# All 19 kept halves of the shared expert set among the expert pages, none behind the last page

### What is the reference?

```python
def _expert(x, w1, b1, w3, b3, w2, b2):
    h = jax.nn.silu((x @ w1 + b1) * (x @ w3 + b3))
    return h @ w2 + b2
...
x = _layernorm(x + recurrent_block(x))          # scan of 256 steps, state of 16
...
scores = jax.nn.softmax(xf @ gate_w.T, axis=-1)
biased = scores + gate_b
_, idx = lax.top_k(biased, K)                    # K = 2 of E = 8
w = jnp.take_along_axis(scores, idx, axis=-1)
rw = zeros((T, E)).at[arange(T)[:, None], idx].add(w)
...                                              # oe: each expert's result
y = jnp.einsum('te,ted->td', rw, oe)
z = _expert(xf, sw1, sb1, sw3, sb3, sw2, sb2)    # the shared expert
out = _layernorm(x + y + z)
```

### What was edited?

`AFTER`, the number of kept shared halves behind the last page, goes from 6 to 0. The 19 halves then stand behind pages 2, 5, ..., 56; pages 57 to 70 follow each other with nothing between them, and nothing but the last sums follows page 70. The number of units, their work and every other constant stay. The slots of all later stages follow from the order.

```diff
-    APART, FILL, AFTER, BETWEEN = 0, 0, 6, 3
+    APART, FILL, AFTER, BETWEEN = 0, 0, 0, 3
```

### What does the profiler show before the change?

One profiled execution on the slowest core, in us unless ns is written; L12 is line 12 of the kernel. 1 busy time (PEld: TensorE's weight loads), 2 busy tenths in 40 slices (PEclk: granted clock), 3 DMA queues, 4 the chain that ended last, 5 costly groups with the idle time before them and its releaser, 6 DMA issues.

```text
span 517.1 us, 11146 instructions
## 1 busy us (share of the span) xinstructions
PE 449.2 (87%) x2842; PEld 351.2 (68%) x2842; DVE 340.8 (66%) x1514; ACT 336.1 (65%) x870; POOL 308.0 (60%) x337
## 2 busy tenths in 40 slices
PE   4869999999999988778898597999999999998861
PEld 3546766666666665667887486888888887776530
DVE  5453589898898989674757833455544476667762
ACT  3655777777777775464575445777777777776553
POOL 4100004767676775575677777777667778886431
PEclk9987999999999999888998888999999999999996
DMA  3673112333333222586465665567768787831872
GB/s 110 137 233 107 51 47 75 98 94 99 94 97 93 75 77 74 161 247 188 138 176 149 184 202 164 160 198 219 207 186 236 251 265 219 246 144 30 285 277 81
DMA packets 58228, 79.81 MB, mean 154 GB/s; under 512 B 11182, under 2 KB 37803, under 8 KB 58166
## 3 DMA queue, kind: packets, MB, share of 16 engines
q1 hardware_dynamic: 48940, 61.64, 41.5%
q0 software_dynamic: 8640, 16.93, 9.2%
q10 hardware_dynamic: 586, 0.53, 0.3%
HBM read 47.85 MB, written 25.84 MB: 142 GB/s over the span
## 4 chain that ended last, share of the span: by engine, by line
PE 54%; DVE 19%; issue 7%; DMA 5%; ACT 5%; POOL 4%; SPq 3%; ACTq 1%; DVEq 0%; POOLq 0%
PE py L1288 8%; PE p L1271 7%; PE py L1289 7%; PE ph L1281 7%; PE p L1276 7%; PE pu L1343 4%; PE pt L1425 3%; DMA weights<-ys 3%; POOL ys L575 3%; PE pm L1402 2%; DVE z L1077 1%; ACT hT L657 1%; DVE x L1149 1%; PE pu L1230 1%; ACT t3b L641 1%
## 5 line engine op out<-in xcount | busy, mean ns | idle before, releaser
L575 POOL DMA_INDIRECT ys<-yp,xp x142 | 145.3, 1023 | 53.5 <-issue 38.1
L568 POOL DMA_INDIRECT xs<-x,place_i x128 | 123.9, 968 | 58.4 <-issue 23.0
L657 ACT ACTIVATE hT<-pu,bu 16x32 f32<-16x32 f32 x256 | 78.6, 307 | 59.9 <-PE pu L1343 55.9
L648 ACT ACTIVATE hid<-z 128x512 f32<-128x512 f32 x103 | 64.7, 628 | 65.9 <-DVE z L1077 64.6
L1343 PEld LDWEIGHTS pu<-hT,aT 128*66 128x66 f32 x512 | 54.2, 140 | 57.9 <-ACT hT L657 52.5
L1343 PE MATMUL pu<-hT,aT 128*66 128x32 f32 x512 | 78.8, 241 | 11.7 <-ACT hT L657 11.3
L1072 DVE SCALAR_TENSOR_TENSOR z<-p,wp,t3a 128x256 f32<-128x256 f32 x71 | 34.3, 483 | 78.1 <-ACT t3a L636 69.5
L1288 PE MATMUL py<-wp,hid 128*128 128x128 f32 x284 | 59.9, 293 | 14.6 <-DVE yp L1098 12.6
L1288 PEld LDWEIGHTS py<-wp,hid 128*128 128x128 f32 x284 | 45.6, 195 | 30.2 <-DVE yp L1098 20.8
L556 POOL TENSOR_TENSOR rstd_in<-ve_in,neghalf 128x4 f32<-128x4 f32 x16 | 16.4, 1026 | 66.3 <-DVE ve_in L794 66.3
L1289 PE MATMUL py<-wp,hid 128*128 128x128 f32 x284 | 55.8, 279 | 0.0
(11 more groups left out here) (264 smaller groups left out, 960.7 us busy)
## 6 DMA issues: line engine op xcount, KB each, us to landing
wp<-packed SPq DMA_DIRECT2D x71, 320.0 KB, 3.3
xp<-xs SPq DMA_DIRECT2D x71, 130.0 KB, 2.9
weights<-ys SPq DMA_DIRECT2D x16, 512.0 KB, 4.7
xt<-in_L_attn_x SPq DMA_DIRECT2D x16, 256.0 KB, 3.2
x<-x SPq DMA_DIRECT2D x16, 256.0 KB, 2.7
packed<-weights SPq DMA_DIRECT2D x1, 2560.0 KB, 8.6
ys<-yp,xp POOLq DMA_INDIRECT x142
yb<-x SPq DMA_DIRECT2D x16, 128.0 KB, 2.8
```

Source lines behind the costliest of these rows:

```text
L568: g.indirect_dma_start(out=xs[:, :], out_offset=bass.IndirectOffsetOnAxis(ap=place_i[b % NB][:, c, t * Q + q:t * Q + q + 1], axis=0), in_= ...
L575: g.indirect_dma_start(out=ys[:, :], out_offset=bass.IndirectOffsetOnAxis(ap=xp[j % NX][:, h, DEST:DEST + 1].bitcast(int32), axis=0), in_= ...
L648: nc.scalar.activation(hid[u % NH][:, :], z[u % 2][:, :], ACT.Silu).then_inc(hid_ready, 1)
L657: nc.scalar.activation(hT[k % 2][0:N, c], pu[k % 2][0:N, c], ACT.Tanh, bias=bu[:, 0:1]).then_inc(h_ready, 1)
```

### What were the times without the change?

| | before |
|---|---|
| time, median of three runs | 518.73 us (518.55 to 520.44) |
| the profiled execution, its own time | 518.88 us |
| its span in the profile | 517.1 us |
| TensorE matmul busy | 449.2 us, 87% |
| VectorE busy | 340.8 us, 66% |
| ScalarE busy | 336.1 us, 65% |
| GpSimd busy | 308.0 us, 60% |
| granted TensorE clock, mean | 0.959 |
| share of the chain that ended last: TensorE, VectorE | 54%, 19% |
| scatters of results (`ys<-yp,xp`, line 575) | 142, 1023 ns each |

### Faster or slower?

Run time went up by 2.3%.

| | before | after |
|---|---|---|
| time, median of ten runs each | 519.4 us (518.55 to 523.73) | 532.05 us (528.3 to 537.25) |
| ratio, with its 95% interval | | 1.0226 (1.0191 to 1.0261) |
| span of the profiled execution | 517.1 us | 528.9 us |
| TensorE matmul busy | 449.2 us | 452.8 us |
| GpSimd busy in `ys<-yp,xp` | 145.3 us | 143.3 us |

The kernel became slower: the medians are 12.65 us apart, the two profiled spans 11.8. The ratios leave out runs in a slower state of the chip (here the one of 537.25 us) and are not the quotients of the medians. The medians of the kernel before lie between 518.7 and 520.8 us in the several sets of runs, so a difference of a microsecond or two between medians of four runs says little.

A forecast was written before the change was run, and what follows sets the result against it. The prediction took TensorE to set the pace where the change acts. Its terms, 13.6 - 3 + 1 + 1 = 12.6 us at the outside, were taken as 11.8, giving 530.5 us, range 526.5 to 534.5.

The forecast's parts named there:

- the main term: Six halves set among pages 41 to 56: they delay page 70 by 6 x 2.26 = 13.6 us of TensorE's time.
- filled a wait: Behind page 70: the six halves cost nothing, filling the wait for GpSimd's last scatter, which starts 5.55 us late.
- A half among the pages: Stream of pages: each half costs 9.82 - 3 x 2.52 = 2.26 us, 13.6 us for six.
- the sixth early sum: On VectorE: it now falls wholly among pages and costs about 1 us.
- TensorE, busy for all of that time, sets the pace: Among the pages: TensorE, busy for all of 395 to 405 us at full clock, sets the pace.
- GpSimd's delay at the last page: Last page's scatter: queue builds over 14 pages instead of 32, delay 2 to 3 us instead of 5.55, gaining 3 us.
- After TensorE's idle time the first sums: After page 70: TensorE idles some 10 us, its clock falls, and the first last sums lose 1 to 2 us.
- The strongest way to the other side: Among the pages: GpSimd's two scatters per page set the pace, time stays 518.5 us; chance of within half a per cent 0.04.

### Why the prediction held, and where its reason was wrong

The prediction gave 530.5 us (526.5 to 534.5) for all six halves set among the pages, and the kernel takes 532.05 us (ratio to the kernel before 1.0226, interval 1.0191 to 1.0261). The direction and the size held; the engine that it named for the main term did not.

The main cause of the measured outcome is the place of the six halves. Behind the last page they filled a wait, as predicted: with these six left out altogether the kernel took 520.83 us beside 520.79 with them (ratio 1.0007, 0.9973 to 1.0041). That they cost nothing there holds only in sum: without them the last sums began some 2.2 us sooner, counted from the thirteenth of the 19 halves, but took 39.9 us instead of 36.9 at the lower clock. Set among the pages each of them takes its turn in a stream that has no free time: from the thirteenth half (behind page 38, the last that did not move) to the last page's result it took 104.10 us instead of 90.04, 14.06 for six. With three of the six moved it was 6.61 us, 2.2 each.

Point by point:

1. *A half among the pages costs 9.82 - 3 x 2.52 = 2.26 us, 13.6 in all.* Right in size: measured 14.06, with the sixth early sum, for which the prediction had 1 us on VectorE. The rows divide it into 13.56 for the halves, 1.26 for the early sums, which make one more pair of page turns long (3.28 and 3.02 us instead of 2.52), and 0.90 less from the last page's product to its result (3.92 us instead of 4.82); 0.14 is left. The early sums' cost shows on ScalarE, where two normalising activations of 0.86 us together stand between silu and the next bias; turns that hold only the addition on VectorE stay at 2.52 or 2.53 us.

2. *Because TensorE, busy for all of that time, sets the pace.* This is the step that was wrong. With the matmuls of the six halves narrowed to 4 columns, which took some 0.7 us of each half's 2.2 us off TensorE, the distance from half to half stayed at 9.82 us, the time was 532.4 us, and TensorE waited 0.33 us for ScalarE's silu. What fits the pitch exactly is the round trip between ScalarE and VectorE, which the profiles show. In the changed kernel, ScalarE and then VectorE over one page:

```profile
387.14 0.47 ACT L636 ACTIVATE t3a<-p,wp 128x256 f32<-128x256 f32 x1
387.63 0.47 ACT L641 ACTIVATE t3b<-ph,wp 48x256 f32<-48x256 f32 x1
388.73 0.63 ACT L648 ACTIVATE hid<-z 128x512 f32<-128x512 f32 x1 [0.63 <-DVE z L1077]
389.38 0.38 ACT L698 ACTIVATE xpT<-pt 128x256 f32<-128x256 f32 x1
389.66 0.47 ACT L636 ACTIVATE t3a<-p,wp 128x256 f32<-128x256 f32 x1
```

```profile
387.69 0.48 DVE L1072 SCALAR_TENSOR_TENSOR z<-p,wp,t3a 128x256 f32<-128x256 f32 x1 [1.28 <-ACT t3a L636]
388.13 0.48 DVE L1077 SCALAR_TENSOR_TENSOR z<-ph,wp,t3b 48x256 f32<-48x256 f32 x1
```

   Bias to product 0.55 us, second product 0.44, silu 0.60 later, the page's copy 0.65 after that, the next bias 0.28 later: 2.52 us. In a turn in which no page is transposed the copy is missing, and the turn takes 2.25. With a half behind every third page there is one such turn in four: 3 x 2.52 + 2.25 = 9.81 us. ScalarE waits 0.63 us for VectorE in each turn and VectorE 1.28 us for ScalarE. TensorE is a second limit at nearly the same length (its matmuls for one page fill 375.76 to 378.16 us, 2.40, and for another, with a short wait, 387.98 to 390.47, 2.49). With the ScalarE and VectorE work of the six halves nearly emptied and TensorE's left whole, the stretch shrank only from 9.82 to 9.54 us, and with all three emptied to 9.38. So the cost is that of a turn in the pipeline, 1.8 us even for an almost empty unit. The rows of that last kernel show TensorE waiting 0.33 us for the silu of the page ahead of the half, and ScalarE 0.39 us for the matmuls of the page behind it, which TensorE does in its fixed order: the chain runs through the whole work of the two neighbours. That this chain is all of the 1.8 us was not tried by itself.

   The Trainium skill, "Perfetto Trace Analysis", section "Identifying the Most-Contended Engine", warns that the busy share of TensorE's matmuls is a poor measure of how close a kernel is to its roofline, and takes the busy share of the weight loads in its place. From 395 to 405 us of the kernel before, the matmuls were busy for 10.00 of 10 us, and taking away part of their work changed nothing, which agrees. The weight loads were busy for 8.58 us, more than GpSimd (7.56) or ScalarE (7.30), so that share points at TensorE too: only the waits of one turn showed the round trip.

3. *GpSimd's delay at the last page falls from 5.55 us to 2 or 3.* Measured 2.26. The reason given, that the delay grows with the number of pages that stand alone (14 instead of 32), is wrong: with three halves moved, 23 pages stood alone and the delay was 6.46 us, more than with 32. In the kernel before, the delay only grew from 0.76 to 1.54 us over pages 39 to 51 and was back at 0.78 us at page 55. Then GpSimd met the early sums:

```profile
424.29 1.86 POOL L575 DMA_INDIRECT ys<-yp,xp  x1 [0.35 <-issue]
...
427.45 1.38 POOL L556 TENSOR_TENSOR rstd_out<-ve_out,neghalf 128x4 f32<-128x4 f32 x1
429.03 1.04 POOL L575 DMA_INDIRECT ys<-yp,xp  x1 [0.20 <-issue]
```

   From page 55's first scatter to page 56's it took 4.74 us instead of 2.58, because one scatter was lengthened (see the last section) and GpSimd also computes the reciprocal square root of each early sum's layer norm (line 556). The delay jumped to 3.40 us and stayed between 3.4 and 6.4 up to the last page. In the changed kernel the same pair of events stands at page 53 (427.49 to 432.24 us, 4.75), where the moved half behind it gives GpSimd time, and the delay at page 54 is 0.78 us. So the halves do let GpSimd catch up, as predicted, but that 2.26 lies in the predicted 2 to 3 us is in part luck.

4. *After TensorE's idle time the first sums lose 1 to 2 us.* The term was a little small: from the first sum to the end 39.35 us instead of 36.93, 2.4 us. TensorE had idled 10.13 us, the granted clock was 0.50 (1.2 GHz), and the second and third matmul pairs started 1.28 us apart instead of 0.64. With 70 extra matmuls before the sums the first sum ran at full clock, the clock fell again after a gap of 1.97 us, and it took 38.3 us to the end; the span fell by 1.0 us and the median by 2.1. Whether the clock accounts for all of the 2.4 us is not shown. The Trainium skill, "TensorE: Matmul & The Clock Gate", part 1, describes two levels, the lower one for an array that has been idle; the windows in which TensorE only idled show 0.50, in agreement.

5. *The strongest way to the other side: GpSimd's two scatters pace the pages, and the time stays at 518.5 us.* It did not happen: behind five of the six moved halves GpSimd waited 2.4 to 2.8 us for the next page.

6. Not in the sum: 0.9 us less from the last scatter to the first sum, and 0.5 us by an earlier start of the stream. With the terms above they give the 11.8 us between the spans.

### What carries over to other kernels?

Independent work is nearly free where the engines of its path wait for something else, here behind the last page, while the scatters drain and are read back (six halves cost some 2.2 us there, and the clock that they held gave it back); in a stream that is always waiting on itself the same work costs a full turn. An engine that reads as busy for all of a stretch is not yet its limit: add up the hand-overs of one turn (here 0.55 + 0.44 + 0.60 + 0.65 + 0.28 = 2.52 us) and see whether they fit the pitch. Before the filling work of such a wait is moved or taken away, count what it does for TensorE's clock: leaving it out made the last sums 3 us longer and ate what it gained.

### What did the runs show that was not expected?

GpSimd's scatter instructions take longer when they meet an addition of two 128x512 tiles on VectorE. In the kernel with three halves moved, GpSimd and then VectorE:

```profile
449.56 1.86 POOL L575 DMA_INDIRECT ys<-yp,xp  x1 [0.30 <-issue]
...
453.01 1.70 POOL L575 DMA_INDIRECT ys<-yp,xp  x1 [0.30 <-issue]
```

```profile
449.89 0.67 DVE L1186 TENSOR_TENSOR xt<-weights 128x512 f32<-128x512 f32 x1
...
453.18 0.67 DVE L1194 TENSOR_TENSOR xt<-xt,yb 128x512 f32<-128x512 f32 x1
```

These two scatters take 1.86 and 1.70 us instead of 0.98, and both end 0.86 us after the addition has ended (450.56 and 453.85 us). The other runs show the same: every scatter of results that took over 1.1 us met such an addition, either under way at its start or begun at most 0.34 us after it. One that had run longer was not held up: in the kernel with three halves moved the scatter at 461.17 us took 0.98 us though an addition began at 461.59. How many of them meet depends on the phase of the two streams: all scatters of results together took 145.3 us before and 143.3 after the change. The Trainium skill, "GPSIMD Engine Reference", section "Key points", says that GpSimd shares its SBUF interfaces with VectorE and contends with instructions that have two SBUF inputs; these rows fit it. With three halves moved, GpSimd fell behind at page 54 (the delay was 0.78 us there and 3.40 at page 55) with no half left behind a later page, and seven later scatters took 1.39 us or more. With all six moved it met the same at page 53 with a half right behind that page and another behind page 56, and of the later scatters one took that long. That this explains the delay of 6.46 us against 2.26 is argued from the rows and was not tried by itself.

With the matmuls of the six halves narrowed to 4 columns behind page 70, the windows from 464 to 476 us show TensorE busy for 4.00 of 4 us and yet a granted clock of 0.50: the kernel with six nearly empty halves was slower (522.94 us, 1.0064 times the kernel before, 1.002 to 1.0107) than with six whole ones.
